# The order of TensorE's work in the first stage of a window layer: products ahead of the back-transposes

**Profile.** How to read it: one execution, slowest core, us unless ns; L and a number is a source line. 1 busy time by engine, 2 the same in 40 slices (tenths; PEclk the granted TensorE clock), 3 DMA queues, 4 the chain that set the end, 5 groups by cost and what they waited for, 6 DMA issues and landing times. The chain is left out here.

```text
span 699.7 us, 10500 instructions; the slowest of 8 cores (697.0 to 699.7 us)
## 1 busy us (share of the span) xinstructions
PE 615.4 (88%) x3651; PEld 498.5 (71%) x3651; DVE 518.0 (74%) x842; ACT 395.9 (57%) x801; POOL 407.5 (58%) x286
## 2 busy tenths in 40 slices
PE   9997789679878978896776769789999999999997
PEld 6674566457556755664555646679999999999997
DVE  6698999999999999999989995595444334343344
ACT  2767666876787679668766664545134124133143
POOL 3299899879897988998799883486000000000000
PEclk9999899999999999999866689989999999999999
DMA  8364533223434544344566710400000000000000
GB/s 185 59 136 94 121 106 110 92 83 103 102 93 81 105 98 106 79 110 95 153 137 144 131 37 1 101 1 2 1 14 1 14 14 1 14 14 1 14 10 18
DMA packets 38692, 48.64 MB, mean 70 GB/s; under 512 B 7152, under 2 KB 37872, under 8 KB 38384
## 3 DMA queue, kind: packets, MB, share of 16 engines
q1 hardware_dynamic: 35520, 44.36, 28.6%
q10 hardware_dynamic: 3120, 3.62, 1.8%
HBM read 45.90 MB, written 2.06 MB: 69 GB/s over the span
## 5 line engine op out<-in xcount | busy, mean ns | idle before, releaser
L921 POOL TENSOR_TENSOR drive<-du,brow 128x1152 f32<-128x1152 f32 x95 | 251.8, 2651 | 9.3 <-DVE du L1039 9.3
L1028 DVE TENSOR_TENSOR_SCAN hst<-far,drive 128x385 f32<-128x385 f32 x192 | 175.0, 943 | 5.2 <-ACT far L716 4.9
L716 ACT ACTIVATE far<-delta,aneg 128x384 f32<-128x384 f32 x192 | 111.0, 585 | 57.6 <-DVE hst L1028 55.2
L502 PE MATMUL gather<-ident,prod 128*128 128x128 f32 x864 | 123.6, 294 | 9.4 <-ACT gather L716 9.4
L502 PEld LDWEIGHTS gather<-ident,prod 128*128 128x128 f32 x864 | 110.5, 153 | 22.0 <-issue 14.5
L1337 POOL TENSOR_SCALAR trs<-tmv 96x3 f32<-96x3 f32 x16 | 7.5, 467 | 194.3 <-DVE tmv L1702 193.8
L896 POOL TENSOR_TENSOR prod<-hst,crow 128x384 f32<-128x384 f32 x96 | 89.6, 933 | 36.2 <-DVE hst L1028 18.8
L497 PE MATMUL cps<-low,pick_r 128*128 128x384 f32 x96 | 52.1, 542 | 57.1 <-DVE prod L1012 56.8
L1012 DVE TENSOR_TENSOR prod<-hst,cps 128x768 f32<-128x768 f32 x96 | 89.1, 928 | 6.5 <-issue 4.1
L1025 DVE TENSOR_TENSOR_SCAN hst<-gather,carry,drive 128x384 f32<-128x384 f32 x80 | 79.7, 996 | 5.6 <-PE gather L502 5.6
L497 PEld LDWEIGHTS cps<-low,pick_r 128*128 128x128 f32 x96 | 19.1, 199 | 88.7 <-DVE prod L1012 83.3
(11 more groups left out here) (244 smaller groups left out, 1276.7 us busy)
## 6 DMA issues: line engine op xcount, KB each, us to landing
brow<-rows_dram SPq DMA_DIRECT2D x96, 192.0 KB, 3.9
crow<-crows_dram SPq DMA_DIRECT2D x96, 192.0 KB, 4.4
out_dram<-x_a SPq DMA_DIRECT2D x8, 144.0 KB, 1.8
weights<-wmm_dram ACTq DMA_DIRECT2D x1, 1024.0 KB, 7.7
weights<-wkt_dram ACTq DMA_DIRECT2D x1, 1024.0 KB, 9.5
x_a<-x_dram SPq DMA_DIRECT2D x1, 936.0 KB, 8.0
out_dram<-x_b SPq DMA_DIRECT2D x8, 72.0 KB, 2.0
weights<-wmt_dram ACTq DMA_DIRECT2D x1, 512.0 KB, 6.9
```

What stands on the lines that cost most here:

```text
L502: return nc.tensor.matmul(gather_flat[:, bass.ts(b, P)], src[:, b % ND, bass.ts(b // ND, P)], ident[:], is_transpose=True, start=(s == 0 a ...
L716: nc.scalar.activation(decay[m], delta[:, par, m, :], ACT.Exp, scale=aneg[:, m, s:s + 1]).then_inc(decayed.sem, 1)
L921: nc.gpsimd.tensor_tensor(drive[:, t % RING, :, 1:], du[:], brow[:, t % RING, :].unsqueeze(1).broadcast_to([P, ND, TC]), ALU.mult).then_in ...
L1028: nc.vector.tensor_tensor_scan(hst[:, s % RING, m, :], far[:, m // 2, 0:1 + TC], drive[:, s % RING, m, :], 0.0, ALU.mult, ALU.add).then_in ...
```

**Old kernel.**

| what | us |
|---|---|
| median of 3 runs | 701.75 (700.9 to 701.78) |
| the profiled execution's own time | 701.54 |
| its span on the slowest core (core 5) | 699.7 |
| spans of the eight cores | 697.0 to 699.7 |
| TensorE matmuls busy | 615.4 (88%) |
| VectorE busy | 518.0 (74%) |
| ScalarE busy | 395.9 (57%) |
| GpSimd busy | 407.5 (58%) |

**Reference program.**

```python
xn = layer_norm(x.transpose(0, 2, 3, 1), norm1_g, norm1_b).transpose(0, 3, 1, 2)
xw = get_window(xn)                      # (windows, 16 * 192)
wf = sedenion_full_weight(w_sed)         # einsum('ijk,jde->idke'), 16 blocks by 16 blocks
xw = xw @ wf
y = gelu(reverse_window(xw, c)...) @ proj_w + proj_b
x = x + y
hbr = layer_norm(x...)                   # then fc1, gelu, fc2, and x + hbr
```

**Patch.** In each step of the stage TensorE now does the products of group t - 3 ahead of the back-transposes of group t - 2. The other engines' programs and the order in which PSUM banks are handed out stay as they are.

```diff
@@ -1505,8 +1505,6 @@
                 if given(g):
                     pe.wait_ge(x1_set.sem, x1_set.after(head, f"{g}b"))
                     turn(f"H{g}", x1_a[:, bass.ts(g, GT)], x1_b[:, bass.ts(g, GT)])
-                if given(group_at(t, NORM)):
-                    back(f"H{group_at(t, NORM)}")
                 p = group_at(t, PRODUCTS)
                 if given(p):
                     pe.wait_ge(tpp_set.sem, tpp_set.after(head, f"{p}1"))
@@ -1514,6 +1512,8 @@
                         pe.wait_ge(turned_over, 2)
                     for tile in range(3):
                         window(0, tile, [p])
+                if given(group_at(t, NORM)):
+                    back(f"H{group_at(t, NORM)}")
```

**Effect.** The edit cost 0.82% of the run time.

| | before | changed |
|---|---|---|
| median | 701.75 us | 707.75 us |
| lowest run | 700.9 us | 705.24 us |
| ratio to before | | 1.0082 (1.0068 to 1.0095), 5.75 us of 701.75 |
| the profiled execution's own time | 701.54 us | 708.86 us |
| its span on the slowest core | 699.7 us (core 5) | 707.1 us (core 0) |

In a second set of runs the changed kernel took 707.57 us against 701.99, ratio 1.0072 (1.0056 to 1.0089). One execution of five, of 716.31 us, had two cores at a lower clock throughout (0.914 against 0.95) and is left out of the ratio, from which the 5.75 us are worked out; the medians themselves differ by 6.0.

The account below looks back on a forecast made before the run. TensorE was taken to bound the stage. Six steps of 4.33 us, 26.0 instead of 19.4, lose 6.6 us; the start regains 0.5 to 1.6, leaving 5.3 us of loss: 707.0 us, range 704.8 to 709.0.

Parts of the forecast that it names:

- TensorE bounds the stage: In the stage's steady steps TensorE is never idle: 0.63 us transposes, 0.65 back-transposes, 2.23 products, 3.5 us a step.
- a delay in it reaches the end in full: From the last product to the end the chain of waits stays almost wholly on TensorE, so delays carry through.
- the path turns into back-transposes, ScalarE's copies, products: Steps from the second group's products to the eighth's: 4.33 us each, with or without a new group.
- 1.95 + 0.15 = 2.10 us: In each step: 1.95 us from back-transposes' start to the second `tpp` copy's end, about 0.15 for TensorE to restart.
- 2.23: In each step: us that TensorE takes for one group's products.
- The loss from the second group's products on: Six steps from the second group's products to the eighth's take 26.0 us instead of 19.4: 6.6 us lost.
- The gain at the start: First group's products start near 458.7 instead of 460.6, so the second group's start 0.5 to 1.6 us earlier.
- the clock was to rise sooner: At the stage's start, granted clock 0.62: TensorE, busy sooner, should get the high clock sooner too.
- the sum of 6.6 - 1.3 = 5.3 us: Whole stage: loss in the later steps less the gain at the start, 5.0 to 6.1 us, taken as 5.3.
- The worse case: In the stage's steps, TensorE gaps of 0.8 to 1.4 us hold the clock low for some steps, 2 us each.

**Why the prediction was right in its direction and size, and wrong in some of its terms.**

The main cause: in the changed order a group's products follow its back-transposes with only the next group's transposes between them. ScalarE's three copies of the back-transposed group take longer than that, so TensorE waits in every step. Seven waits of 6.3 us in all appear where there was none, and the kernel takes 707.75 us instead of 701.75 (ratio 1.0082, 1.0068 to 1.0095). Three runs show it. With the changed order kept, but a group's products let through in two parts so that the first 8 of 18 need not wait for the last copies, the ratio was 0.9997 (0.9987 to 1.0008). With the changed order kept and all products one step later, it was 1.0018 (1.0007 to 1.0029). With one more copy of 0.59 us on ScalarE in each step, the waits grew to 9.8 us and the ratio from 1.0072 to 1.0142 (1.0126 to 1.0157); part of that is the clock, which fell again on five cores.

Point by point:

- That TensorE bounds the stage and that a delay in it reaches the end in full held. From the first product of the main loop to the last instruction both slowest cores took 212.2 us (699.7 - 487.5 before, 707.1 - 494.9 after).
- That the path turns into back-transposes, ScalarE's copies, products, at 4.33 us a step with or without a new group, held: 4.25 us, in all of the last six steps. The sum came out because two of its terms missed in opposite ways. From the start of the back-transposes to the restart of TensorE it had 1.95 + 0.15 = 2.10 us, and the trace of the changed kernel has 1.77 (469.33 to 471.10). For the products up to the next back-transposes it had 2.23, and the trace has 2.47. Why the products took longer than in the kernel before was not looked into.
- The loss from the second group's products on was forecast as 6.6 us. It was 6.2 to 6.4: 28.1 us to the main loop on every core, against 21.7 to 21.8 before.
- The gain at the start was the step that failed. It was taken as 0.5 to 1.6 us, and 1.3 of it went into the sum, because the first group's products no longer stand behind back-transposes that wait for VectorE, and the clock was to rise sooner. They did start 2.4 us sooner (8.9 us into the stage instead of 11.3 on the median core). But the clock rose sooner on seven cores only, and on the core that set the time as late as before, 14.5 us into the stage. There the lead was down to about 0.4 us when the second group's products began (15.9 us into the stage instead of 16.3), while six cores kept 1.9 to 2.3 us and one 3.9. By the traces the sum of 6.6 - 1.3 = 5.3 us should have been about 6.3 - 0.4 = 5.9. The times can't decide between the two: the ratios allow 4.8 to 6.7 us, and 3.9 to 6.2 in the second set. With only the first products moved the ratio was 0.9997 (0.9987 to 1.0008), so no gain of 1 us was left there; part of the lead was lost again to waits for VectorE. With all but the first products moved it was 1.0089 (1.0069 to 1.0109), which is not clear of the whole change's 1.0082 and 1.0072 either way.
- The worse case, that the gaps hold the clock low, didn't come: from the second group's products on, the granted clock was 1.00 on all eight cores. Only when the waits were made longer by 0.5 us each did five cores lose it again.

Why the start gave so little: the reckoning was for one core, and the time is that of the slowest of eight. In the kernel before, the first products ran at a mix of clocks too, but the second group's started within 0.2 us of one another on all cores (16.2 to 16.4 us into the stage), which goes with a clock that rose at nearly the same point of the stage on all of them (14.0 to 14.5 us). In the changed kernel it didn't. The first products took 4.48 us on a core with the low clock of 1.2 GHz throughout, 3.3 to 3.8 on most, 2.49 on one with 2.4 GHz throughout, and the stage 44.0, 42.3 and 40.5 us. In a second profile four cores of eight had 44.0. The longest core's stage grew by 44.0 - 38.25 = 5.7 us, the median core's by 4.3. The measured 5.75 us agree with the longest core's, though the slowest core depends also on when each core enters the stage, which in one profile scatters by 2.1 to 3.5 us from core to core. The spans of all executions behind the ratios bear it out: from the kernel before to the changed one the mean over the cores went from 698.8 to 703.2 us, by 4.4, and the mean of the slowest core from 700.4 to 705.5, by 5.1. With all but the first products moved they were 705.1 and 706.9, in three executions: so on the mean core the early start of the whole change was worth about 1.9 us, on the slowest 1.4, but the slowest core of the whole change scatters by 3.7 us from one execution to the next, so the 1.4 are not secured. With the two-part wait, which takes the long waits away, the mean core was 0.8 us ahead of the kernel before, the slowest 0.5.

Which of the three a core gets isn't set by the program alone: eight cores with the same instructions differ within one execution. The Trainium skill, "TensorE: Matmul & The Clock Gate", section "What's actually happening", says that the window in which activity is judged runs freely and doesn't start with the kernel, so that the moment of the change varies from run to run. The trace agrees that the moment varies: the clock rose 11.1 to 11.3 us into the stage on six cores and at 14.5 on another. That the free run is the cause, and with it of the spread of 40.5 to 44.0 us, was not tried here by a run of its own.

**What to carry to other kernels.**

When an in-order engine both makes something and uses what another engine makes of it, count the work that lies between the two in its program and compare it with the other engine's whole round trip: here 1.1 us (469.33 to 470.45), or 0.5 in the last steps, against 1.8 (469.33 to 471.10). If the order must be kept, split the wait, so that work which needs only the first result starts on it; with the two-part wait the ratio to the kernel before was 0.9997 instead of 1.0082, all of the loss within 0.001. And a gain at a place where the clock is just changing must be reckoned for the unluckiest core, as the slowest core sets the time.

**What was not expected of the hardware.**

- Cores that run the same instructions differed by up to 3.4 us in one stage of 42 us (40.55 to 43.98). All of it arose ahead of the second group's products; from there to the main loop they were within 0.06 us of one another. The granted clock over the first 18 matmuls was 0.50, 0.67 or 1.00.
- Back-to-back matmul work was no guarantee of the high clock at once: with the products in place right behind the transposes, core 0 was busy without a gap from 458.9 to 464.6 and had 0.50 for all of it.
- Gaps of 0.65 to 1.3 us in steps of 4.25 us left the clock at 1.00 for 28 us (busy 22.18 of 28.07). With gaps of up to 1.8 us in steps of 4.73 us (busy 17.09 of 24.00 on core 1) it fell to 0.50 on five of eight cores in the last 10 us of the stage.
